# Splitting the second half's weights inside the first half's tiles and keeping them in DRAM as bf16 pairs

### Which function is being tuned?

```python
# per core: x (4224 x 1024, f32), weights 1024 x 1024 f32
# layer 1: gated linear attention, 8 heads of 128
n = layernorm(x)
q = silu(n @ Wq.T); f = sigmoid(n @ Wk.T); k = 1 - f; v = n @ Wv.T
S_t = exp(log_sigmoid(f_t))[:, None] * S_{t-1} + k_t[:, None] * v_t[None, :]
o_t = q_t @ S_t
x = x + layernorm((rmsnorm(o) * norm_w) @ Wo.T)
# layer 2: channel mixing
n = layernorm(x); p = n shifted by one token
xr = mu_r * n + (1 - mu_r) * p; xk = mu_k * n + (1 - mu_k) * p
r = sigmoid(xr @ W_r.T); kk = square(relu(xk @ W_k.T))
x = x + layernorm(r * (kk @ W_v.T))
```

### What was edited?

The splits of wo, wk2, wr and wv2 leave the turn. In the steady first-half tiles (2 to 15) each block is loaded as float32 into one half of the staging buffer `wst`, split into the pair `wp` that lies on the other half, and stored to DRAM: three blocks a tile up to tile 6 (two in tile 2) and two a tile from tile 7 on, 32 in all. The buffer is shared with `lnp`, the LayerNorm pair that is turned by DMA. In the turn each weight comes as a finished pair in two DMAs of 2 MB, which wait for the same products as before and for the last store of that weight.

```diff
+    w_scr = {nm: nc.dram_tensor(nm + "_scr", [D, 2 * D], BF16).ap()
+             for nm in ("wo", "wk2", "wr", "wv2")}
...
+    with ExitStack() as raw:
+        wp = sb(raw, "wp", [128, 2, 2, D], BF16)[:, 1]
     wst = sb(ctx, "wst", [128, 2, D], F32)
...
+    staged, to_stage = {}, [(nm, ci) for nm in ("wo", "wk2", "wr", "wv2") for ci in range(NCH)]
+
+    def stage_load():
+        if to_stage:
+            nm, ci = to_stage[0]
+            land[nm, ci] = dma(wst[:, 0, :], w_in[nm + "T"][ci * 128:(ci + 1) * 128, :], "WL",
+                               *wst_free[0])
+
+    def stage_split():
+        if not to_stage:
+            return
+        nm, ci = to_stage.pop(0)
+        if nm == "wo":
...
+        else:
+            evh = sop(lambda e: e.activation(out=wp[:, 0, :], in_=wst[:, 0, :], func=AF.Copy),
+                      land[nm, ci], *wst_free[1])
+            evl = vop(lambda e: e.tensor_tensor(wp[:, 1, :], wst[:, 0, :], wp[:, 0, :],
+                                                ALU.subtract), evh)
+        wst_free[0] = [evl]
+        staged[nm] = dma(w_scr[nm][ci * 128:(ci + 1) * 128, :].rearrange("p (a n) -> p a n", a=2),
+                         wp, "WS", evl)
+        wst_free[1] = [staged[nm]]
+
+    def fetch_pair(nm, *free):
+
+        for b in range(0, NCH, 4):
+            split_ev[nm, NCH - 1] = dma(
+                W[nm][:, b:b + 4], w_scr[nm][b * 128:(b + 4) * 128, :].rearrange(
+                    "(c p) (a n) -> p c a n", p=128, a=2), "L" + nm, staged[nm], *free)
...
     for p in range(2, nt - 1):
+        if 2 < p <= 6:
+            stage_split()
         k_tile(p)
...
         turn_dma(p + 1)
+        stage_load()
         v_job(p, 0, 0)
         gla_rms(p - 1, 1)
+        stage_split()
+        stage_load()
         store_o(p - 1)
         prep(p, 0)
         v_job(p, 0, 1)
         v_job(p, 1, 0)
+        stage_split()
+        if p < 6:
+            stage_load()
         prep(p, 1)
         v_job(p, 1, 1)
...
-                split("wr", 2 * i2, 2 * i2 + 1, free=[evv])
...
-                    fetch("wv2", range(6, 8), *evg)
...
-                    split("wv2", 4 * j + 2 * h, 4 * j + 2 * h + 1, free=evg)
...
-    fetch("wo", range(8), evk)
+    fetch_pair("wo", evk)
     gate(L)
     gla_scores(L - 1, 0)
-    split("wo", 0, 1, free=[evk])
     q_job(L, 0)
     q_job(L, 1)
-    split("wo", 2, 3)
...
-    split("wo", 4, 5)
...
-    split("wo", 6)
...
-    fetch("wk2", range(6), evq)
-    split("wo", 7)
+    fetch_pair("wk2", evq)
...
-    fetch("wk2", range(6, 8), evq)
...
-    split("wk2", 0, free=[evq])
     v_job(L, 1, 0)
     wo_chunk(1, 0)
-    split("wk2", 1)
     turn_chunk(1)
...
-    fetch("wr", range(6), evv)
+    fetch_pair("wr", evv)
...
     gla_scores(L, 0)
     gla_out(L, 0)
-    split("wk2", 2)
     gla_scores(L, 1)
...
     bt["xk"] = mix(muk, xk_h, xk_l, bt["xk_mm"])
-    split("wk2", 3)
     bt["xr"] = mix(mur, xr_h, xr_l, bt["xr_mm"])
-    split("wk2", 4, 5)
     wo_chunk(2, 0)
     gla_rms(L, 0)
     gla_out(L, 1)
-    split("wk2", 6, 7)
     wo_chunk(2, 1)
-    fetch("wr", range(6, 8), evv)
...
-    fetch("wv2", range(6), *evg)
+    fetch_pair("wv2", *evg)
```

More of the change, by code:

```diff
@@ L121, in build_program @@
     ctx = ExitStack()
-    sets = {"wk": 0, "wq": 1, "wv": 2, "wo": 0, "wk2": 1, "wr": 2, "wv2": 0}
-    bld = Bld(nc, ctx, ["LC", "LI", "LX", "LX0", "LX1", "LO0", "LO1", "SO", "SL", "LT", "SB0", "SB1",
+    sets = {"wk": 0, "wq": 1, "wv": 2}
+    bld = Bld(nc, ctx, ["LC", "LI", "LX", "LX0", "LX1", "LO0", "LO1", "SO", "SL", "LT", "WL", "WS", "Lwo", "Lwk2", "Lwr", "Lwv2", "SB0", "SB1",
                         "V", "S", "G", "T"] + [f"W{i}{ci}" for i in range(3) for ci in range(NCH)])
@@ L206, in split @@
             w = [land[nm, ci]] + ([split_ev[nm, ci - 2]] if ci >= 2 else list(free))
[L207 to L221, removed]
+            evh = sop(lambda e, ci=ci, sl=sl: e.activation(out=wh[:, ci, :], in_=sl,
+                                                           func=AF.Copy), *w)
+            evl = (low or vop)(lambda e, ci=ci, sl=sl: e.tensor_tensor(
+                wl[:, ci, :], sl, wh[:, ci, :], ALU.subtract), evh)
             split_ev[nm, ci] = evl
@@ L224, in split @@
                 wst_free[ci + 2 - NCH] = [evl]
+    staged, to_stage = {}, [(nm, ci) for nm in ("wo", "wk2", "wr", "wv2") for ci in range(NCH)]
[9 more added lines that the diff above has]
+        if nm == "wo":
+            evh = sop(lambda e: e.activation(out=wp[:, 0, :], in_=wst[:, 0, :], func=AF.Identity,
+                                             scale=nw[:, ci:ci + 1]),
+                      ev_c, land[nm, ci], *wst_free[1])
+            evl = vop(lambda e: e.scalar_tensor_tensor(
+                wp[:, 1, :], wst[:, 0, :], nw[:, ci:ci + 1], wp[:, 0, :], ALU.mult,
+                ALU.subtract), evh)
[3 more added lines that the diff above has]
+            evl = vop(lambda e: e.tensor_tensor(wp[:, 1, :], wst[:, 0, :], wp[:, 0, :],
+                                                ALU.subtract), evh)
+        wst_free[0] = [evl]
[7 more added lines that the diff above has]
+                    "(c p) (a n) -> p c a n", p=128, a=2), "L" + nm, staged[nm], *free)
     def whole(nm):
@@ L937, in wk2_tile @@
         for i2 in range(4):
-            if q == 1:
-                split("wr", 2 * i2, 2 * i2 + 1, free=[evv])
-                if i2 == 3:
-                    fetch("wv2", range(6, 8), *evg)
             i, bank, evt = feat_job(*pair("wk2"), xk_h, xk_l, i2, ts, whole("wk2"),
```

### Where does the old version spend its time?

The page is one execution under the profiler, slowest core; times in us unless marked ns, Lnnn a source line. Parts: engine busy times, 40 slices in busy tenths (PEclk is TensorE's granted clock), DMA queues, the critical chain, the costliest instruction groups (busy, mean ns, idle before and its releaser), DMA issues.

```text
span 2692.6 us, 52867 instructions; the slowest of 8 cores (2689.9 to 2692.6 us)
## 1 busy us (share of the span) xinstructions
PE 2602.9 (97%) x19528; PEld 1756.1 (65%) x19528; DVE 1280.2 (48%) x2127; ACT 1107.5 (41%) x1317; POOL 411.8 (15%) x351
## 2 busy tenths in 40 slices
PE   7999999999999999997579999999999999999998
PEld 7677888777777778883345655656555665556654
DVE  5644444444344444444555444454445544455443
ACT  5655555555556555553352222222222222222222
POOL 0422223333323222223000000000000000000000
PEclk9999999999999999999789999999999999999999
DMA  7022221222222222234031001110011001110000
GB/s 230 18 71 64 64 56 40 41 56 64 64 64 64 64 64 64 60 96 131 29 110 48 32 24 40 48 47 28 29 40 48 33 33 39 40 48 32 32 24 24
DMA packets 105517, 148.30 MB, mean 55 GB/s; under 512 B 70192, under 2 KB 70448, under 8 KB 105264
## 3 DMA queue, kind: packets, MB, share of 16 engines
q1 hardware_dynamic: 105264, 144.93, 17.6%
HBM read 81.47 MB, written 48.76 MB: 48 GB/s over the span
## 4 chain that ended last, share of the span: by engine, by line
PE 92%; DVE 3%; ACT 2%; issue 1%; POOL 1%; DMA 0%; DVEq 0%; ACTq 0%; POOLq 0%
PE ps L241 48%; PE ps L258 35%; PE ps L638 3%; PE ps L282 2%; PE ps L578 2%; PE ps L603 1%; PE ps L901 1%; DVE st L293 1%; DVE wr L220 0%; DVE xm L923 0%; DVE wk L220 0%; DVE x L880 0%; POOL ebk L531 0%; DMA xt<-xN 0%; PE ps L663 0%
## 5 line engine op out<-in xcount | busy, mean ns | idle before, releaser
L258 PE MATMUL ps<-xk_h,wk 128*128 128x256 bf16 x2048 | 339.6, 273 | 3.5 <-DVE wk L220 3.5
L258 PE MATMUL ps<-lnh,wq 128*128 128x256 bf16 x1920 | 319.3, 273 | 0.0
L241 PE MATMUL ps<-wo,o_h 128*128 128x512 bf16 x1056 | 315.9, 381 | 2.3 <-DVE A_l L589 2.3
L258 PE MATMUL ps<-lnh,wk 128*128 128x256 bf16 x1920 | 316.9, 273 | 0.0
L241 PE MATMUL ps<-wr,xr_h 128*128 128x512 bf16 x1024 | 305.9, 380 | 11.0 <-DVE wr L220 11.0
L241 PE MATMUL ps<-wv,lnh 128*128 128x512 bf16 x1056 | 314.0, 379 | 0.0
L241 PE MATMUL ps<-wv,kc_h 128*128 128x512 bf16 x1024 | 304.6, 379 | 0.0
L258 PE MATMUL ps<-xk_l,wk 128*128 128x256 bf16 x1024 | 279.9, 273 | 0.0
L258 PE MATMUL ps<-lnl,wk 128*128 128x256 bf16 x960 | 261.7, 273 | 0.0
L258 PE MATMUL ps<-lnl,wq 128*128 128x256 bf16 x960 | 261.7, 273 | 0.0
L298 POOL TENSOR_TENSOR aa<-v,mhalf 128x1 f32<-128x1 f32 x98 | 53.7, 548 | 1142.3 <-DVE v L296 1142.3
(11 more groups left out here) (151 smaller groups left out, 4397.8 us busy)
## 6 DMA issues: line engine op xcount, KB each, us to landing
xt<-xN SPq DMA_DIRECT2D x16, 1024.0 KB, 7.9
x<-xN SPq DMA_DIRECT2D x16, 1024.0 KB, 5.1
outN<-x SPq DMA_DIRECT2D x32, 512.0 KB, 2.7
ln_scr<-lnp SPq DMA_DIRECT2D x14, 1024.0 KB, 10.1
oh_scr<-os_h SPq DMA_DIRECT2D x16, 512.0 KB, 4.3
ol_scr<-os_l SPq DMA_DIRECT2D x16, 512.0 KB, 4.7
o_h<-oh_scr SPq DMA_DIRECT2D x15, 512.0 KB, 3.4
o_l<-ol_scr SPq DMA_DIRECT2D x15, 512.0 KB, 4.3
```

What stands on the lines that cost most here:

```text
L241: op("tensor", lambda e, xo=xo, wo=wo, ci=ci, first=first, last=last: e.matmul(bank[:], xo[:, ci, js], wo[:, ci, hs], start=first, stop=last),
L258: last=last: e.matmul(bank[:, os], wo[:, ci, ds], xo[:, ci, ts], start=first, stop=last),
```

### How long did it take before?

| | before |
|---|---|
| time, median of 3 | 2693.82 us (2693.66 to 2694.4) |
| the profiled execution: time, span | 2694.41 us, 2692.6 us |
| TensorE matmuls | 2602.9 us busy, 97% |
| VectorE | 1280.2 us, 48% |
| ScalarE | 1107.5 us, 41% |
| GpSimd | 411.8 us, 15% |
| DMA moved | 148.30 MB, mean 55 GB/s |
| granted clock of the cores | 0.986 to 0.987 |

### Faster or slower?

Run time went down by 0.95%.

The changed kernel takes 2668.12 and 2669.02 us against 2693.66 to 2694.4 us; the ratio is 0.9905, with a 95% interval of 0.9888 to 0.9923. (Other executions ran at a lowered clock on some cores, 2702.91 and 2789.67 us here, which pulls the median of four to 2685.97 us and says nothing of the change, and since the ratios of the experiments still hold a few with some cores at 0.980 to 0.983, the experiments are compared by their lowest times.)

A forecast was written before the change was run, and what follows sets the result against it. TensorE was taken to set the time, waiting only in the turn. Gains of 11.0 (wr), 3.5 (wk2), 6 (osq), 2 (lnd) and 3 (clock) sum to 25.5 us, giving 2668 us, range 2661 to 2682.

The forecast's parts named there:

- The waits that name a split: At the turn between halves, TensorE's waits for the wr and wk2 splits vanish: 11.0 us and 3.5 us.
- The splits that stand in front of other work: In the turn's ScalarE and VectorE queues: some 6 us off the osq wait, about 2 us off the lnd wait.
- The clock, which was to come back sooner: In the turn, less idle time restores the clock sooner for the first wk2 and wr tiles, about 3 us.
- What the staging (loads, splits and stores in the steady tiles) costs there: In steady first-half tiles, two or three added splits a tile fit into slack, costing nothing or 1 to 2 us.
- the strongest rival: In steady tiles, splits awaiting queued loads delay PSUM evacuations, stalling TensorE: 74 us, 2742 us; slower by over 0.2% given 0.06.
- a term of 8 us: In the turn, splits standing before the osq and lnd waits: some 6 us and about 2 us expected to go.

### Why was the prediction right?

The forecast was 2668 us, and the kernel took 2668.12 us. The main cause of the gain is shown: the 32 splits of weight blocks into a high and a low part no longer stand in the queues of ScalarE and VectorE between the last tile of the first half and the first tiles of the second. With copies and subtractions of the same size put back in their places, and the first product with each weight waiting for them, the kernel took 2696.04 us at its lowest, while the weights still came as finished pairs; without them, otherwise alike, it took 2664.68 us. These runs, and the others told of below, have plain DMAs in place of the two transposing ones of each steady tile; the kernel before then takes 2693.77 us.

**The waits that name a split, forecast at 11.0 us for wr and 3.5 us for wk2.** Right. Both are gone, and the stretch from the last osq product to the first wr product went from 37.5 to 23.7 us, 13.8 us for a forecast of 14.5. With the splits of wr and wv2 alone put back, the wait for wr was 11.1 us again and the part of the program from the first wo product on was 12.5 us longer (1451.9 against 1439.4 us on one core). That leaves 18.6 of 31.1 us for wo and wk2, by subtraction.

**The splits that stand in front of other work, forecast at 6 us for the wait for osq (the squared attention output) and 2 us for the one for lnd (the LayerNorm output of the second half), with the waits for A_l (the low part of the attention scores) unchanged.** The mechanism was right, the size too small and put on the wrong waits. The wait for osq lost only 2.7 us (22.1 to 19.4), the one for lnd 5.3 us (9.5 to 4.2), and the two for A_l 4.4 and 1.6 us (13.8 to 9.4, 2.3 to 0.7). Together that is 14.0 us, and the stretch from the first wo product to the last osq product became 15.6 us shorter. The step that failed was to follow each split to the one wait it stands before. In one long chain over two engines TensorE meets the delay at whichever product comes next, so it is better summed over the stretch. That this part comes from places in the queue and not from waited-for results was shown by a run with the same copies and subtractions in the queues and no product waiting for them: from the first wo product to the last store it took 1460.2 us, against 1439.4 us without them and 1470.5 us in the kernel before, so 20.8 of the possible 31.1 us. Of these, 14.9 us lie before the last osq product; the other 5.9 us lie behind it, partly in a wait that neither kernel has (last section). The Trainium skill, Perfetto Trace Analysis, section "Tensor Engine Instruction (MATMUL, LD_WEIGHTS)", says that the queues of ScalarE and VectorE are strictly first in, first out. These 20.8 us agree with it.

**The clock, which was to come back sooner, forecast at 3 us for the first wk2 and wr tiles.** Right in sum, wrong in place. Over the whole turn, from the first wo product to the first result store, the same matmuls kept TensorE busy for 150.44 us in place of 153.60 us, 3.2 us less, at a granted clock of 0.90 in place of 0.84. Before and after (columns as for the windows above):

```profile
1218.70:1434.70 216.00, 153.60 (x945) 88.94 (x944) 113.98 (x167) 80.47 (x94) 25.84 (x25) 0.84 0.23 74
```

```profile
1223.20:1407.60 184.40, 150.44 (x943) 87.63 (x942) 82.01 (x141) 52.19 (x66) 21.96 (x24) 0.90 0.26 87
```

The two tiles named hold 1.5 us of it: the wr stretch gave 2.2 us (47.69 to 45.50 us busy up to the first store), the wk2 stretch took 0.7 us more (23.01 to 23.70 us); the other 1.7 us came before the last osq product. The first half of the wr tile took 20.72 us in place of 22.77 us, at a granted clock of 1.00 in place of 0.92, and the first wk2 tile, which now starts right behind the long wait, took 23.66 us at a clock of 0.88. Here are the two wr stretches, with the wk2 stretch of the kernel after between them:

```profile
1387.00:1411.00 24.00, 23.99 (x109) 11.27 (x110) 11.36 (x11) 11.81 (x14) 0.00 (x0) 0.92 0.11 42
```

```profile
1338.00:1362.00 24.00, 23.77 (x200) 20.22 (x201) 10.67 (x21) 7.36 (x9) 1.83 (x4) 0.88 0.76 260
1362.00:1384.00 22.00, 22.00 (x110) 10.72 (x108) 1.56 (x3) 3.76 (x7) 0.00 (x0) 1.00 0.02 6
```

**What the staging (loads, splits and stores in the steady tiles) costs there, forecast at nothing to 2 us.** Right. From the first osq product, which stands in the program of tile 2, to the first wo product the slowest core needed 1074.6 us against 1073.1 us, and there are 1.2 us of new waits of TensorE. Four of the eight cores lost nothing (1072.6 us), three others 0.9 to 2.2 us. ScalarE does stand still for a staged load that has not landed, up to 5.9 us (start, us, what, and in brackets the idle time before it):

```profile
331.18 0.60 ACT L507 ACTIVATE vt_h<-ps 128x512 bf16<-128x512 f32 x1 [3.27 <-PE ps L272]
337.67 1.15 ACT L234 ACTIVATE wp<-wst,nw 128x1024 bf16<-128x1024 f32 x1 [5.90 <-DMA wst<-woT]
```

That is the mechanism of the strongest rival, splits that hold up evacuations of PSUM for 74 us in all. It exists, and TensorE hardly feels it. From 160 to 1190 us ScalarE stood still for staged loads for 32.4 to 33.4 us in all on the four cores that lost nothing, and for 38.4 to 44.9 us on the four that lost. With plain DMAs in place of the transposing ones it was 2.1 to 27.3 us, and no core lost anything (1072.6 us on each). So in the profiled executions the loss in the steady tiles came only with the transposing DMAs beside the staged loads, as the rival had it, at about a fiftieth of its price.

**The sum.** Forecast 25.5 us less. The turn gave 31.6 us: 14.5 us in the waits for wr and wk2, 14.0 us in the four others and 3.2 us by the clock, to within 0.1 us. The slowest core lost 4.5 us before the turn, 3.0 us of them ahead of the staging (last section) and 1.5 us in the steady tiles, and 0.3 us after it; 26.8 us are left at the last result store. The match to a tenth of a us is luck: a term of 8 us that measured 14.0 us and a loss not in the sum cancelled.

### What carries over to other kernels?

Between two phases that are each bound by one engine, look for preparation in the in-order queues of the others: it costs there even where nobody waits for its result, and the same work is nearly free in a phase where those queues have slack. Price it over the whole stretch between the phases, not wait by wait, and expect a moved wait to be made up of several that shrink. Keeping the result in DRAM costs a store and a load (33.6 MB more here), which cost at most 2.2 us on any core here: both ends could be asked for early. After rewriting a helper that other stages use too, compare the instruction counts of each engine: here eight copies changed engines that way, unasked.

### What did the runs show that was not expected?

The change also moved work that it isn't about. The kernel before makes the high parts of the eight blocks of `wv` on VectorE (`split("wv", ..., high=vop)`); the rewritten `split` still takes `high` and no longer uses it, so these eight copies now run on ScalarE (its instructions go from 1317 to 1325, those of VectorE from 2127 to 2119):

```diff
-                if high:
-                    evh = high(lambda e, ci=ci, sl=sl: e.tensor_copy(wh[:, ci, :], sl), *w)
```

There they stand before the evacuations of a first-half gate tile (`kf`), which start 4.1 us later (start us, us, engine, what; before, then after):

```profile
61.57 2.83 ACT L461 ACTIVATE kf<-ps 128x512 f32<-128x512 f32 x4
```

```profile
59.31 2.26 ACT L212 ACTIVATE wv<-wv_f 128x1024 bf16<-128x1024 f32 x2
61.79 1.06 ACT L212 ACTIVATE wv<-wv_f 128x1024 bf16<-128x1024 f32 x1 [0.22 <-DVE wv L214]
63.19 1.06 ACT L212 ACTIVATE wv<-wv_f 128x1024 bf16<-128x1024 f32 x1 [0.34 <-DVE wv L214]
...
65.67 2.83 ACT L492 ACTIVATE kf<-ps 128x512 f32<-128x512 f32 x4
```

TensorE waits 1.9 us for them on the slowest core. The wait stands at 0.4 to 2.3 us on every core profiled of every run built on the changed kernel, and in neither kernel without it. The first osq product starts at 146.3 to 148.6 us after and at 144.0 to 145.6 us before, which is up to 3.0 of the 4.5 us lost before the turn. The traces show the wait and what stands before it; that putting the copies back on VectorE wins these 1.9 us wasn't tried, and the other 1.1 us are open.

With copies and subtractions of the size of the splits in the turn's queues that no product waited for, a wait of 4.5 us on the mixing chain appeared at the wk2 products of the second half's next tile, which neither the kernel before nor the change has. Once TensorE no longer waited for wr, it reached that tile before VectorE did; that the copies and subtractions in the places of wr and wv2 are what made VectorE late is argued from the order of the queues, and not tried alone.
